# A two-layer graph network on one core: output blocks placed among the late products, a divided first block, and a subtraction moved to GpSimd

**Profiler page.** How to read it: one execution, slowest core, us unless ns; L and a number is a source line. 1 busy time by engine, 2 the same in 40 slices (tenths; PEclk the granted TensorE clock), 3 DMA queues, 4 the chain that set the end, 5 groups by cost and what they waited for, 6 DMA issues and landing times.

```text
span 2194.0 us, 44371 instructions
## 1 busy us (share of the span) xinstructions
PE 1894.7 (86%) x13923; PEld 1418.8 (65%) x13924; DVE 1653.8 (75%) x5083; ACT 931.7 (42%) x1604; POOL 1525.4 (70%) x1597
## 2 busy tenths in 40 slices
PE   0977889888889999999999988998988889867897
PEld 0764556655666666776767666776766677755676
DVE  8988777886787777776776778777767888874565
ACT  3214656665565555554554433433333333332001
POOL 5777777777777777777777777777777777776000
PEclk9968999999999999999999999999989998877897
DMA  6434545535345445444443443444443343342551
GB/s 161 138 78 127 202 147 174 175 114 170 108 131 176 113 129 177 126 124 133 121 118 108 112 125 91 123 136 116 123 133 103 92 128 89 78 115 53 197 169 45
DMA packets 177187, 278.56 MB, mean 127 GB/s; under 512 B 89223, under 2 KB 129463, under 8 KB 171114
## 3 DMA queue, kind: packets, MB, share of 16 engines
q1 hardware_dynamic: 122060, 140.18, 20.5%
q0 software_dynamic: 50016, 76.92, 15.9%
q10 hardware_dynamic: 4896, 58.72, 6.9%
HBM read 185.63 MB, written 90.04 MB: 126 GB/s over the span
## 4 chain that ended last, share of the span: by engine, by line
POOL 56%; issue 21%; PE 10%; DVE 7%; DMA 3%; ACT 1%; POOLq 1%; DVEq 1%; SPq 0%; ACTq 0%
POOL gat L748 56%; PE apply_ps L1024 2%; PE count_ps L1002 2%; DMA gat<-node_table,idx 2%; PE w_ps L989 1%; PE agg_ps L1011 1%; PE hid_ps L1024 1%; DVE h_all L1439 1%; DVE hot L1410 1%; DVE acc L1427 1%; PE hid_ps L980 1%; PE count_ps L1024 1%; DMA arena<-edge_flat 1%; PE count_ps L1173 1%; ACT stage_words L858 1%
## 5 line engine op out<-in xcount | busy, mean ns | idle before, releaser
L748 POOL DMA_INDIRECT gat<-node_table,idx x1563 | 1508.0, 965 | 483.9 <-issue 480.8
L858 ACT ACTIVATE stage_words<-count_ps 128x490 f32 (+6 forms) x1208 | 658.2, 545 | 882.0 <-PE count_ps L1002 774.8
L1439 DVE TENSOR_SCALAR h_all<-iota,num_now 128x490 f16<-128x490 f16 (+6 forms) x1568 | 620.9, 396 | 47.9 <-PE count_ps L1002 40.6
L989 PE MATMUL w_ps<-w2t_sb,arena 97*128 97x96 f32 x3136 | 470.4, 300 | 196.3 <-DVE arena L1510 194.8
L989 PEld LDWEIGHTS w_ps<-w2t_sb,arena 97*128 97x128 f32 x3136 | 447.2, 216 | 248.5 <-DVE arena L1510 226.6
L1002 PE MATMUL count_ps<-h_all 128*128 128x490 f16 (+6 forms) x2416 | 567.2, 342 | 20.9 <-ACT stage_words L858 13.5
L1441 DVE TENSOR_SCALAR h_all<-iota,num_now 128x256 f16<-128x256 f16 (+1 forms) x1568 | 447.9, 286 | 0.0
L1510 DVE TENSOR_TENSOR arena<-w_ps,gat 128x768 f32<-128x768 f32 x196 | 186.7, 952 | 233.9 <-DMA gat<-node_table,idx 233.6
L1002 PEld LDWEIGHTS count_ps<-h_all 128*128 128x128 f16 x2416 | 222.1, 107 | 212.2 <-issue 109.4
L1011 PEld LDWEIGHTS agg_ps<-hot,arena 128*96 128x96 f32 x3136 | 317.0, 176 | 28.1 <-issue 9.3
L1011 PE MATMUL agg_ps<-hot,arena 128*96 128x96 f32 x3136 | 322.0, 259 | 6.3 <-DVE acc L1452 6.3
(11 more groups left out here) (166 smaller groups left out, 948.9 us busy)
## 6 DMA issues: line engine op xcount, KB each, us to landing
acc<-counts_dram SPq DMA_DIRECT2D x21, 1344.0 KB
gat<-node_table,idx POOLq DMA_INDIRECT x1563
edge_parts<-arena SPq DMA_DIRECT2D x196, 108.0 KB
arena<-edge_parts SPq DMA_DIRECT2D x392, 54.0 KB
arena<-edge_flat SPq DMA_DIRECT2D x49, 288.0 KB
counts_dram<-stage_words ACTq DMA_DIRECT2D x5, 2688.0 KB
counts_dram<-stage_words ACTq DMA_DIRECT2D x4, 3136.0 KB
acc<-counts_dram SPq DMA_DIRECT2D x14, 896.0 KB, 4.7
```

What stands on the lines that cost most here:

```text
L748: pool.indirect_dma_start(gat[s][:, j, :], None, table[0], bass.IndirectOffsetOnAxis(ap=idx[s][:, j:j + 1], axis=0)).then_inc(gat_in[s], 16)
L858: nc.scalar.activation(stages[t % 2][:, :, bass.ds(at_column + part * x.nodes, x.nodes)], count_ps[fill % BANKS][:, 0:x.keys].rearrange("p ...
L989: last = nc.tensor.matmul(w_ps[:, j, 0:D], hid[:, j * P:(j + 1) * P], w2t_sb[:, :], start=True, stop=True)
L1439: nc.vector.tensor_scalar(key_hot(v, tile, x), iota16[:, 0:x.keys].rearrange("p (q r) -> p q r", q=Q), now[:, 0, j:j + 1], None, ALU.is_equal)
```

**Old kernel.**

| what | value |
|---|---|
| median of 3 runs | 2192.01 us (2191.48 to 2194.95) |
| profiled execution, own time | 2195.85 us |
| span of its profile | 2194.0 us |
| mean granted clock of TensorE | 0.92 of 2.4 GHz |
| busy over the span | PE 1894.7, DVE 1653.8, ACT 931.7, POOL 1525.4 us |
| 2055 to 2134 us: PE, DVE busy; clock | 73.52 us, 51.58 us of 79.00; 1.00 |
| 2134 to 2194 us: PE, DVE busy; clock | 43.94 us, 32.16 us of 60.00; 0.73 |

**Reference program.**

```python
h = relu(layernorm(x))
w = relu(edge_attr @ W1.T + b1) @ W2.T + b2            # 200000 x 96
agg = segment_sum(w * h[src], dst)
x = x + relu(h @ Ws.T + bs + agg @ Wn.T + bn)          # layer 0
h = relu(layernorm(x))
s = segment_sum(h[src] @ W + b, dst)
deg = segment_sum(ones, dst)
x = x + s / maximum(deg, 1)                            # layer 1
```

**Patch.** Four things are changed.

- `STARTS` gives eight blocks for the update: tiles 0 to 2 and 3 to 6 in place of the first seven; the second of them is made in the loop from slot 150 on. Slots from 180 on may hold an early event of seven tiles, not fourteen.
- An output block is made among the late products, as soon as the turns that reach it are merged (`FINISH`, `WHOLE`, `OUTPUT`); the product reads `acc[1]` with no copy. Only block 0 is left behind the last `merge_add`. The load of `x1` for the outputs is issued before the late loads. The bases of the turns get limits for this, tested and applied in small VectorE steps.
- The two merge products write one row of 256 columns, so that `merge_add` is one operation; the copy ahead of `select` goes; both `apply` jobs of an entry come before the merge of the entry before.
- In the first normalisation GpSimd, not VectorE, subtracts the mean; two preparations of weights and edges come after all blocks.

```diff
-FINAL = {6: 16, 5: 32, 4: 52, 3: 72, 2: 96, 1: 124}
+STARTS = [0, 3, *range(Q, TILES, Q)]
+SIZES = [end - first for first, end in zip(STARTS, [*STARTS[1:], TILES])]
+FINAL = {7: 16, 6: 32, 5: 52, 4: 72, 3: 96, 2: 124, 1: 150}
+ORDER = [7, 6, 5, 4, 3, 2, 1, 0]
+OUT_ORDER = [6, 5, 4, 3, 2, 1, 0]
...
-    if clash or not now or max(sizes) < 2 * Q:
+    if clash or not now or max(sizes) < (2 * Q if AT < 180 else Q):
...
+FINISH = {6: 7, 5: 11, 4: 16, 3: 21, 2: 25, 1: 30}
+WHOLE = {k: max(r for r in range(1, len(LATE)) if k not in FINISH or LATE[r][0] < FINISH[k]) for k in OUT_ORDER}
+OUTPUT = {k: min(WHOLE[k] + 2, len(LATE)) for k in OUT_ORDER}
...
             for it in range(BLOCKS):                       # GpSimd
+                pool.wait_ge(mean_step, it * 2 + 2)
+                pool.tensor_tensor(rows, x_sb[:, tiles, :], stat[:, 0, tiles].unsqueeze(2).to_broadcast([P, Q, D]),
+                                   ALU.subtract).then_inc(centered, 1)
...
             def merge(event, u):                           # TensorE
-                for m in range(CHUNKS):
-                    last = nc.tensor.matmul(merge_ps[:, SPAN[m]], folds[u][:, m, :], select[u][:, SPAN[m]], start=True, stop=True)
+                common = NEAR[1][0]
+                nc.tensor.matmul(merge_ps[:, common:CW], folds[u][:, 1, :], select[u][:, SPAN[1]], start=True, stop=False)
+                nc.tensor.matmul(merge_ps[:, common:P], folds[u][:, 0, :], select[u][:, common:P], start=False, stop=True)
+                nc.tensor.matmul(merge_ps[:, 0:common], folds[u][:, 0, :], select[u][:, 0:common], start=True, stop=True).then_inc(merged, 1)
...
             def merge_add(event, t):                       # VectorE
-                for m in range(CHUNKS):
-                    to = acc[1][:, bass.ds(base + NEAR[m][0], NEAR[m][1] - NEAR[m][0])]
-                    nc.vector.tensor_tensor(to, to, merge_ps[:, SPAN[m]], ALU.add).then_inc(merge_added, 1)
+                to = acc[1][:, bass.ds(base, CW)]
+                nc.vector.tensor_tensor(to, to, merge_ps, ALU.add).then_inc(merge_added, 1)
...
+            def last_products(n, k):                       # TensorE
+                for q in range(Q):
+                    column = FRONT + (k * Q + q) * P
+                    last = nc.tensor.matmul(w_ps[:, q, 0:D1], acc[1][:, column:column + P], w_sb[:, :], start=True, stop=True)
             for r in range(len(LATE)):
                 late_apply(r, 0)
+                late_apply(r, 1)
                 if r > 0:
                     merge(len(EVENTS) + r - 1, 1 + (r - 1) % 2)
-                late_apply(r, 1)
+                for n, k in enumerate(OUT_ORDER):
+                    if r == OUTPUT[k]:
+                        pe.wait_ge(merge_added, len(EVENTS) + WHOLE[k] + 1)
+                        last_products(n, k)
...
             for r in range(len(LATE)):                     # VectorE
                 event, u = len(EVENTS) + r, 1 + r % 2
                 if r > 0:
                     fold(2 * event, u, banks[2 * r % len(banks)])
+                    fold(2 * event + 1, u, banks[(2 * r + 1) % len(banks)])
                     select_nodes(event, LATE[r][0], u)
                     dve.wait_ge(merged, event)
                     merge_add(event - 1, LATE[r - 1][0])
-                    fold(2 * event + 1, u, banks[(2 * r + 1) % len(banks)])
+                for n, k in enumerate(OUT_ORDER):
+                    if r == OUTPUT[k] + 1:
+                        output(n, k)
```

More of the change, by code:

```diff
@@ L123, in ready_tiles @@
 def ready_tiles(t):
-    return Q * sum(ready <= CLOSE[t] + 1 for ready in READY.values())
+    return sum(SIZES[k] for k, ready in READY.items() if ready <= CLOSE[t] + 1)
 EARLY = [ready_tiles(t) for t in range(TURNS)]
@@ L150 @@
 USED = [-S, -S]
-AT = READY[4] + 1
+AT = READY[5] + 1
 while AT < GROUPS - 7:
@@ L154 @@
     now = [u for u in OPEN if AT > OPEN[u] and AT >= USED[u] + S]
-    lowest = Q * min(k for k in READY if READY[k] < AT)
+    lowest = STARTS[min(k for k in READY if READY[k] < AT)]
     closed = [t for t in range(TURNS - 1) if CLOSE[t] + S <= AT]
     sizes = [min(HALF_TILES, OUTSIDE[t] - lowest) for t in closed]
-    if clash or not now or max(sizes) < 2 * Q:
+    if clash or not now or max(sizes) < (2 * Q if AT < 180 else Q):
         AT += 1
@@ L200, in parts_wait @@
 def parts_wait(lo):
-    return DVE_STEPS * ((TILES - lo + Q - 1) // Q)
+    return DVE_STEPS * sum(first + size > lo for first, size in zip(STARTS, SIZES))
 def gnn_program(nc, x, src_ids, src_cols, dst_ids, dst_flat, edge_flat, w1b, w2t, b2, wst, bs, wnt, bn, w, b, out):
@@ L467, in gnn_program @@
         out_ready = sem("out_ready")
-        out_written = sem("out_written")
+        out_written = [sem(f"out_written{u}") for u in range(2)]
         r_go = sem("r_go")
@@ L491, in nodes, with written, block_of @@
             return t.rearrange("(t p) d -> p t d", p=P)
+        def written(n):
+            return 16 * (n // 2 + 1 + (n % 2 == 0 or n >= BLOCKS))
+        def block_of(n):
+            return ORDER[n] if n < UPDATES else n - UPDATES
         def block_loads(n):
@@ L661, in _ @@
                 load_counts(r)
-            store_block(BLOCKS - 1, ORDER[-1])
+            store_block(UPDATES - 1, ORDER[-1])
+            sp.wait_ge(x1_out, 16 * UPDATES)
+            sp.wait_ge(counted, FILL0[GROUPS])
+            sp.dma_start(h_all[:, 0:TILES * D], x1_dram).then_inc(x_fin_in, 16)
             stage_done_with(1)
@@ L665, in _, with store_output @@
                 load_counts(r)
+            def store_output(n, k):
+                o, t0 = (xb, rb)[n % 2], k * Q
+                full = Q if k < BLOCKS - 1 else Q - 1
+                sp.wait_ge(out_ready, n + 1)
+                sp.dma_start(nodes(out[t0 * P:(t0 + full) * P, :]), o[:, 0:full, :]).then_inc(out_written[n % 2], 16)
+                if k == BLOCKS - 1:
+                    sp.dma_start(out[(TILES - 1) * P:N, :], o[0:LAST, Q - 1, :]).then_inc(out_written[n % 2], 16)
+            between = [k for k in OUT_ORDER if OUTPUT[k] + RING + 1 < len(LATE) - 1]
             for r in range(RING, len(LATE) - 1):
@@ L668, in _ @@
                 load_counts(r)
[L669 to L672, removed]
+                for n, k in enumerate(between):
+                    if r == OUTPUT[k] + RING + 1:
+                        store_output(n, k)
+            for n, k in enumerate(OUT_ORDER):
+                if k not in between:
+                    store_output(n, k)
             sp.wait_ge(bad_ready, 1)
@@ L679, in _ @@
                 sp.wait_ge(x_fin_in, 16)
+                for n in (BLOCKS - 2, BLOCKS - 1):
+                    sp.wait_ge(out_written[n % 2], written(n))
                 sp.sem_inc(r_go, 1)
@@ L693, in _ @@
                         sp.dma_start(ea[0][half * HI:half * HI + ER, :], rows[:, half * HALF:(half + 1) * HALF]).then_inc(r_in, 16)
[L694 to L697, removed]
+                for k in range(UPDATES):
+                    load_block(UPDATES + k, k)
+                    store_block(UPDATES + k, k)
+                sp.wait_ge(dve_up, 2 * UPDATES * DVE_STEPS)
                 sp.dma_start(nodes(table[1]), parts1_rows[:, :, :]).then_inc(r_table, 16)
@@ L705, in _ @@
                 sp.wait_ge(r_group, 2 * GROUPS + 1)
+                for n, k in enumerate(OUT_ORDER):
+                    store_output(BLOCKS + n, k)
+                for n in (2 * BLOCKS - 2, 2 * BLOCKS - 1):
+                    sp.wait_ge(out_written[n % 2], written(n))
             sp.wait_ge(place_row, 16)
[L708 to L714, removed]
+            for n in (BLOCKS - 2, BLOCKS - 1):
+                sp.wait_ge(out_written[n % 2], written(n))
         @program.gpsimd
@@ L731, in _ @@
             for it in range(BLOCKS):
-                rows = h_sb[:, it * Q:(it + 1) * Q, 0:D]
-                pool.wait_ge(centered, it + 1)
[L734 to L739, removed]
+                tiles = slice(it * Q, (it + 1) * Q)
+                rows = h_sb[:, tiles, 0:D]
+                pool.wait_ge(mean_step, it * 2 + 2)
+                pool.tensor_tensor(rows, x_sb[:, tiles, :], stat[:, 0, tiles].unsqueeze(2).to_broadcast([P, Q, D]),
+                                   ALU.subtract).then_inc(centered, 1)
+                pool.wait_ge(centered, it + 1)
+                pool.tensor_tensor(xc[:, tiles, :], rows, rows, ALU.mult).then_inc(squared, 1)
+            pool.wait_ge(w1_step, 1)
+            pool.tensor_tensor(w1b_sb, w1b_sb, w1_split[:, 0, :], ALU.subtract).then_inc(w1_step, 1)
+            pool.wait_ge(edge_part1, 1)
+            pool.tensor_tensor(edge_rows, edge_rows, edge_split[:, 0, :], ALU.subtract).then_inc(edge_rest, 1)
             for x in SECTIONS:
@@ L935, in _ @@
                     nc.scalar.activation(hid[0:D, :], hid_ps[0:D, :], ACT.Relu).then_inc(r_relu, 1)
[L936 to L947, removed]
+                for k in range(UPDATES):
+                    update(UPDATES + k, k)
```

(70 more changed lines are left out.)

144 lines of the change are left out of this document (63 added, 81 removed).

**After the run.** New time over old: 0.9853, so faster.

| what | before | after |
|---|---|---|
| median time | 2193.01 us (2191.48 to 2194.95, 4 runs) | 2160.57 us (2158.04 to 2164.19, 4 runs) |
| span of the profile | 2194.0 us | 2160.7 us |
| busy: PE, DVE, POOL | 1894.7, 1653.8, 1525.4 us | 1873.0, 1612.6, 1541.9 us |
| mean granted clock of TensorE | 0.92 | 0.93 |

The ratio of the times is 0.9853 (95% interval 0.9834 to 0.9872): 32 us less. The time lies in the range that was given, 2158 to 2181 us, and 9 us under the forecast of 2170.

A forecast was written before the change was run, and what follows sets the result against it. The prediction took late entries with more tiles as bound by TensorE and the main loop's gathers as untouched. Its terms, -22 + 12 - 8 - 5 + 2 - 1 = -22 us, gave 2170 us, range 2158 to 2181.

The forecast's parts named there:

- The tail: End of the kernel, 32.5 us after the last merge_add: six of seven outputs and a copy leave it, 22 us less.
- The outputs among the late products: Late products: six moved output blocks charged 2 us each, 12 us more; each product estimated at 1.5 us.
- The shorter merge: Late entries: one add, no copy and no wait for fresh folds give 0.4 us in some 20 entries, 8 us less.
- The divided block: Around block 0, now three tiles: shorter products and chain, most of 3.71 us of waiting gone, 5 us less.
- The start: Start of the kernel: some 18 small VectorE steps for new limits, 2 us more; subtraction on GpSimd, about 1 us less.
- The strongest way to a slower kernel: Output stores and earlier x1 load delay count loads in SyncE's queue, 5 us per output: 2203 us; chance of slower 0.03.

**Why the sum was too small by a third.**

The forecast was 22 us less, with 2170 us as the likeliest time; the kernel takes 2160.57 us, 32 us less (ratio 0.9853). The main cause of the gain is at the end of the kernel, where six of seven output blocks left a serial tail for the late products; what made it a gain of 32 us and not of some 5 (the outputs moved alone gave 5.3 us) is that the same change shortened those late products too: the new merge shortened the path of each from TensorE to VectorE and back, and the divided block took 77 of their 343 tiles away.

**The tail, forecast as 22 us less: right.** From the end of the last add to the end of the kernel it was 32.5 us and is 9.4, so 23.1 less. The tail was slow beside being serial: its products ran at the lower of TensorE's two clock levels. The windows of the kernel before, for the idle stretch ahead of these products and for the products (columns: busy time of each engine, granted clock, DMA share, GB/s):

```profile
core 0: us, PE busy (x) PEld busy (x) DVE busy (x) ACT busy (x) POOL busy (x), PEclk, DMA share, GB/s
2161.50:2166.00 4.50, 0.00 (x0) 0.00 (x0) 0.00 (x0) 0.92 (x2) 0.00 (x0) 0.55 0.03 7
2166.00:2187.40 21.40, 21.19 (x98) 20.98 (x98) 12.49 (x25) 5.61 (x7) 0.00 (x0) 0.50 0.31 80
```

The kernel after: the late stage (the late products), the last merge, and the one product that is left.

```profile
2049.00:2149.00 100.00, 87.61 (x707) 71.30 (x704) 66.28 (x189) 0.00 (x0) 0.00 (x0) 1.00 0.43 136
2149.00:2151.30 2.30, 0.88 (x6) 0.75 (x6) 0.50 (x2) 0.00 (x0) 0.00 (x0) 0.84 0.40 109
2151.30:2154.70 3.40, 3.30 (x14) 3.06 (x14) 0.02 (x1) 0.00 (x0) 0.00 (x0) 0.50 0.02 5
```

Within the late products a product of seven tiles takes 1.78 us at clock 1.00 (2.4 GHz); behind them the same instructions take 3.30 us at 0.50 (1.2 GHz), after TensorE had idled for 2.84 and 1.25 us. The Trainium skill, "TensorE: Matmul & The Clock Gate", part 1, says that the half rate is the default and that activity releases it; the trace agrees, with 0.50 in the tail and 1.00 in the stage ahead of it.

**The outputs among the late products, forecast as 12 us: right in size.** Counted in the trace of the changed kernel against entries of the same size without an output, the six cost 12.5 us, but not 2 us each: 2.3 us among entries of three tiles (0.8 where TensorE makes the product of the output, which takes 1.78 us and not the 1.5 that was estimated, and 1.5 where VectorE spends 2.2 us on the output), 2.7 among entries of seven tiles, and only 1.6 and 0.8 beside entries of 14 tiles, in which TensorE had work to go on with. In other company they cost more. With only the outputs moved, the late stage grew by 16.2 us and the whole kernel gained 5.3 us; with the new merge in both kernels of the pair it grew by 14.5 us (103.1 to 117.6).

**The shorter merge, forecast as 8 us: the right mechanism, a little small.** An entry of seven tiles took 2.87 us in the kernel before. The forecast called it "a round trip between the engines", and so it was: add and fold on VectorE, merge on TensorE, then back on VectorE the reading of the base (the column that the next add starts at) and that add. The rows of the kernel before, for an entry of 14 tiles and one of seven (L1410 is the fold, L1048 the merge, L1417 the select, L1427 the adds), and behind them the window of eight entries of seven:

```profile
2087.00 0.76 PE L1048 MATMUL agg_ps<-hot 128*97 128x128 f32 x4
...
2088.52 0.83 DVE L1427 TENSOR_TENSOR acc<-acc,agg_ps 97x128 f32 x2 [0.23 <-issue]
...
2149.87 0.82 DVE L1410 TENSOR_REDUCE hot<-count_ps 128x97 f32<-128x291 f32 x2
...
2150.42 0.81 PE L1048 MATMUL agg_ps<-hot 128*97 128x128 f32 x4 [0.32 <-DVE hot L1410]
...
2150.80 0.53 DVE L1417 TENSOR_SCALAR hot<-iota,node_now 128x128 f32<-128x128 f16 x2
```

```profile
2098.80:2121.70 22.90, 20.36 (x146) 14.50 (x144) 16.12 (x56) 0.00 (x0) 0.00 (x0) 1.00 0.76 242
```

The add that starts at 2149.12 is followed by the fold at 2149.87, the merge at 2150.42 to 2151.23, and the next add at 2152.00. Neither engine is full: in the window VectorE is busy 16.12 of 22.90 us and TensorE 20.36. The 0.67 us of idle time ahead of the adds are not a price that stands behind VectorE's work. From the end of the merge to the add it is 0.76 to 0.79 us in 34 of the 35 late adds of this trace, whether VectorE was idle for 0.23 us before it (2087.76 to 2088.52), for 0.67 (2151.23 to 2152.00) or for 1.68 (the last add, 2159.86 to 2160.62). The code has the reason: the base is read behind the wait for the merge.

The new merge takes the fold out of this path (it waits only for the add before, and the folds are made beside it) and one of the two adds. The path is then 2.22 us: add 0.42, merge begun 0.15 after it and 0.88 long (2061.01 to 2061.89), base and next add 0.77 later. An entry of seven tiles then takes 2.42 us and is held by TensorE, which had no gap in it with the new merge alone. The 25 such entries give 25 times 0.45, 11 us; the trace has 10.8 (113.9 to 103.1). The forecast counted 20 entries at 0.4 us. Entries of 14 tiles gained nothing, as forecast (4.10 and 4.17 us). The Trainium skill, "VectorE: DVE Perf Modes", section on the TRN2 errata, gives (N+151)/0.96 ns for an fp32 tensor_tensor add; an estimate by it is 291 ns for 128 columns, 391 for 224 and 424 for 256. The traces agree, with means of 289, 389 and 421 ns in the late products, so that what one add saves in place of two is the fixed part of an instruction and 96 columns that were added twice.

**The divided block, forecast as 5 us: this is the step that failed.** In the forecast it was priced as "Block 0 with three tiles shortens its products and its chain", and no more. The stretch around block 0 did fall by about 4 to 5 us (19.0 to 15.3 with the rest of the change in both kernels). But the schedule uses the new boundary everywhere: early events may now reach down to tile 3, and events of seven tiles are allowed near the end. So the late list lost 77 of 343 tiles to the main loop. With the block undivided and all else changed, the kernel gained only 18 us (ratio 0.9918 in place of 0.9853), so the division is worth about 14 us there and not 5; in that pair of traces the late products are 12.5 us apart. Divided alone, in the kernel before, it gave 8.8 us, 6.4 of them in the late products (113.9 to 107.5).

**What was not foreseen at all is that two of the parts help each other.** The 77 tiles at two products of 0.125 us are 19 us of TensorE. With the old merge, entries of three tiles took 2.88 us, as long as those of seven, for the path between the engines is the same; TensorE just waited longer. With the new merge they take 2.22 us, which is the length of the new path. The merge in turn gave 10.8 us in the late stage alone and 20.8 beside the divided block and the moved outputs, by estimate 4 of these because TensorE's clock fell for short stretches in the kernel with the old merge (granted 0.91 over the late stage, 1.00 in the changed kernel). The three parts alone gave 8.8, 9.0 and 5.3 us, in sum 23, against 32 for all. The medians alone don't prove the coupling: each ratio is uncertain by 0.0012 to 0.0019, and GpSimd's part, 0 to 4 us, is in the gap too. The times from add to add in the traces show it: 2.88 us for three tiles with the old merge, 2.22 with the new.

**The start, forecast as 1 us more (2 for the limits, 1 less for GpSimd): not settled.** GpSimd's subtraction brought the first gather from 37.5 to 33.9 us. In the kernel with only the outputs moved, where the small VectorE steps for the new limits stand alone, group 6 was 6.4 us late and group 13 4.0. VectorE is busy 88 of the 100 us from 60 to 160 in both kernels, so steps there can well cost in full; that they are the cause was not tested. The changed kernel reached the last group 3.7 us later than the kernel before, but this is no price of the start, as kernels with the same start reached it 1.6 us earlier (the old merge put back) and 6.0 us later (the block undivided). The Trainium skill, "GPSIMD Engine Reference", section 3.1, measures a tensor_tensor add of 2048 fp32 elements on GpSimd at 1.96 times VectorE's time; here the subtraction, with 672 elements, takes 1.31 us against 0.86, 1.5 times, and the first gather came earlier all the same, with this work off VectorE. With the subtraction put back on VectorE the ratio was 0.9873, against 0.9853, with intervals that overlap; how much of the gain is left at the end was not settled.

**The strongest way to a slower kernel that the forecast named, loads of counts held up behind other transfers, didn't come up.** SyncE's queue held stores and a load ahead of the count loads, and no wait of TensorE for counts is among the costly ones of the late stage.

**What to carry to other kernels.**

In a stage where two engines alternate, take three times of one round: what the first engine does in it, what the second does, and the path through both from one step to the same step of the next round. The longest is the price of the round, and work taken from another one gains nothing until that is shortened. Idle time ahead of an instruction belongs to such a path if it changes with the work before it while the time from the other engine's last step stays the same. When a change moves a boundary that the schedule is computed from, run through the schedule again and count the work of every list, not only the block that was named. Work moved out of a serial tail costs less where the engine that holds its new place does not do it, and is only a gain by the difference.

**What the runs showed of the hardware.**

- TensorE at the end of the kernel ran at half clock although the granted clock had been 1.00 up to 2149 us, 2.4 us earlier: 14 matmuls took 3.30 us where the same 14 took 1.78 us before, after pauses of 2.84 and 1.25 us. The product behind the last add ran at 0.50 in each of these kernels.
- An add whose address is read from memory began 0.76 to 0.79 us after the event that it waited for, in 34 of 35 late adds of the kernel before and in 29 of 35 of the changed one. The reading (a TENSOR_LOAD of about 0.3 us and register operations) is done beside VectorE's work and not in its place: behind each of five outputs, where the merge had ended 2.1 to 2.3 us before, the add followed VectorE's last instruction without idle time. It cost time because the code reads the base behind the wait for the merge. No run moved the read ahead of that wait; it lies in a stretch of 0.77 us of a path of 2.22.
